# Weighted down biases as one rounded pass over a stack of 72 rows

**Profile.** One profiled execution on the slowest core, in us unless ns is written; L12 is line 12 of the kernel. 1 busy time (PEld: TensorE's weight loads), 2 busy tenths in 40 slices (PEclk: granted clock), 3 DMA queues, 4 the chain that ended last, 5 costly groups with the idle time before them and its releaser, 6 DMA issues.

```text
span 578.8 us, 9893 instructions
## 1 busy us (share of the span) xinstructions
PE 538.7 (93%) x3594; PEld 332.5 (57%) x3594; DVE 484.8 (84%) x922; ACT 454.0 (78%) x724; POOL 225.2 (39%) x189
## 2 busy tenths in 40 slices
PE   4879999999999999999999999989999999999985
PEld 3645556655565655755566555656557565665542
DVE  4799797998879897997979989799888989699871
ACT  2775788887887878878888878879788788897771
POOL 6684432543235331544226432354224532154200
PEclk9998999999999999999999999999999999999995
DMA  6860007100061003500072000720025000620000
GB/s 187 292 239 18 4 1 255 57 1 3 33 233 46 3 2 133 178 1 3 2 236 75 1 3 2 255 56 2 2 62 221 12 2 2 194 100 1 4 1 19
DMA packets 27377, 42.56 MB, mean 74 GB/s; under 512 B 2504, under 2 KB 17920, under 8 KB 25152
## 3 DMA queue, kind: packets, MB, share of 16 engines
q1 hardware_dynamic: 27040, 41.77, 21.9%
q10 hardware_dynamic: 288, 0.16, 0.1%
HBM read 26.82 MB, written 2.25 MB: 50 GB/s over the span
## 4 chain that ended last, share of the span: by engine, by line
PE 60%; DVE 17%; ACT 15%; issue 6%; DMA 1%; SPq 1%; POOL 0%; ACTq 0%; DVEq 0%; POOLq 0%
PE y L428 15%; PE gate_up L370 8%; PE gate_up L372 7%; PE gate_up L371 7%; ACT probs L686 6%; PE values_misc L474 5%; DVE row_max L901 5%; DVE u_buf L891 3%; DVE probs L910 3%; PE values_misc L444 3%; DVE row_max L902 3%; PE scores L444 2%; PE values_misc L485 2%; DVE s_buf L896 2%; PE scores L463 2%
## 5 line engine op out<-in xcount | busy, mean ns | idle before, releaser
L1081 POOL TENSOR_TENSOR aw_buf<-s_buf,comb_all 128x512 f32<-128x512 f32 x128 | 168.2, 1314 | 257.4 <-DVE s_buf L896 179.7
L428 PE MATMUL y<-aw_buf,dn_t 128*128 128x512 f32 x256 | 138.2, 632 | 0.0
L370 PE MATMUL gate_up<-xn_hi,gu_lo 128*128 128x512 f32 x256 | 131.6, 514 | 4.8 <-ACT s_buf L662 3.3
L686 ACT ACTIVATE probs<-probs 128x768 f32<-128x768 f32 x128 | 106.6, 844 | 17.6 <-DVE probs L910 17.6
L896 DVE SCALAR_TENSOR_TENSOR s_buf<-s_buf,u_buf 128x512 f32<-128x512 f32 x128 | 111.8, 873 | 4.3
L662 ACT ACTIVATE s_buf<-gate_up,gate_bias 128x512 f32<-128x512 f32 x128 | 87.6, 685 | 23.2 <-PE gate_up L372 18.8
L372 PE MATMUL gate_up<-xn_hi,gu_hi 128*128 128x512 f32 x256 | 101.3, 396 | 0.0
L371 PE MATMUL gate_up<-xn_lo,gu_hi 128*128 128x512 f32 x256 | 101.0, 394 | 0.0
L668 ACT ACTIVATE u_buf<-gate_up,up_bias 128x512 f32<-128x512 f32 x128 | 87.7, 685 | 2.5 <-PE gate_up L372 2.5
L910 DVE TENSOR_TENSOR probs<-scores,bias 128x768 f32<-128x768 f32 x64 | 60.7, 949 | 16.5 <-PE scores L463 16.4
L632 ACT COPY values_misc<-bias 128x768 f32<-128x768 f32 x64 | 51.4, 804 | 24.4 <-DVE row_max L902 22.1
(11 more groups left out here) (116 smaller groups left out, 679.3 us busy)
## 6 DMA issues: line engine op xcount, KB each, us to landing
comb_all<-comb_dram SPq DMA_DIRECT2D x16, 1024.0 KB, 6.8
q_rows<-qk_hi SPq DMA_DIRECT2D x16, 256.0 KB, 6.0
k_rows<-qk_hi SPq DMA_DIRECT2D x16, 256.0 KB, 6.0
x_in<-in_x SPq DMA_DIRECT2D x8, 256.0 KB, 3.2
probs<-in_gu_t SPq DMA_DIRECT2D x8, 256.0 KB, 5.1
bias<-dist_dram SPq DMA_DIRECT2D x4, 512.0 KB, 6.1
q_rows<-qk_lo SPq DMA_DIRECT2D x8, 256.0 KB, 6.0
k_rows<-qk_lo SPq DMA_DIRECT2D x8, 256.0 KB, 5.5
```

What stands on the lines that cost most here:

```text
L370: nc.tensor.matmul(dst, lo, rhs_hi, start=True, stop=False)
L428: nc.tensor.matmul(Y.ps[:], dn_t[:, k, :], aw_buf[:, k % AW_SLOTS, :], start=False, stop=False).then_inc(slot_free, 1)
L686: nc.scalar.activation(p, p, ACT.Exp).then_inc(probs_ready, 1)
L1081: nc.gpsimd.tensor_tensor(aw_buf[:, k % AW_SLOTS, :], s_buf[:, k % SU_SLOTS, :], comb_all[:, k // 2, :], ALU.mult).then_inc(weighted, 1)
```

**Old kernel.**

| what | value |
|---|---|
| median of three runs | 578.77 us |
| profiled execution, its own time | 580.64 us |
| span in the profile | 578.8 us |
| mean granted TensorE clock | 0.987 |
| PE busy | 538.7 us (93%) |
| VectorE busy | 484.8 us (84%) |
| ScalarE busy | 454.0 us (78%) |
| GpSimd busy | 225.2 us (39%) |
| chain that ended last | PE 60%, VectorE 17%, ScalarE 15%, issue 6% |

**Task.**

```python
topk_logits, topk_idx = jax.lax.top_k(logits, 4)
topk_w = jax.nn.softmax(topk_logits)
combine = zeros((N, 8)).at[arange(N)[:, None], topk_idx].set(topk_w)
...
act = (up + 1.0) * gate * sigmoid(1.702 * gate)
out = einsum('nei,edi->ned', act, down_proj) + down_proj_bias
y = einsum('ned,ne->nd', out, combine)
x = x + attention(xn) + y
```

**Patch.** The bias product's two operands become stacks of 72 rows in float32r. Rows 0 to 7, 32 to 39 and 64 to 71 hold the biases' high parts, their remainders, and the high parts again; against them stand the weights' high parts, the same again, and the weights' remainders; the other rows are zero. VectorE forms the weights' remainders where tokens lie on partitions, ahead of the transposes, which then take 72 columns. GpSimd clears the stacks at the start and splits the biases in tile 0; the biases are loaded three times, and earlier.

```diff
+STACK = 64 + EXPERTS
...
-        dn_bias = sb("dn_bias", [EXPERTS, P])
+        dn_bias_raw = sb("dn_bias_raw", [STACK, P])
+        dn_bias = sb("dn_bias", [STACK, P], F32R)
...
-        combine = sb("combine", [P, TILES, EXPERTS])
-        comb_t = sb("comb_t", [EXPERTS, T])
+        combine = sb("combine", [P, TILES, 96])
+        combine_hi = sb("combine_hi", [P, TILES, EXPERTS], F32R)
+        comb_t = sb("comb_t", [STACK, T], F32R)
...
             load_gu(1)
+            sp.wait_ge(stack_zero, 1)
+            for r in range(0, STACK, 32):
+                load("dn_bias", dn_bias_raw[r:r + EXPERTS, :], ins["dn_bias"])
             load("v_w", wv[:], ins["wv"])
...
-            load("late_w", dn_bias[:], ins["dn_bias"])
...
-                    mm = nc.tensor.transpose(M1.ps[0:EXPERTS, q * P:q * P + P], combine[:, q, :], ident[:])
+                    mm = nc.tensor.transpose(M1.ps[0:STACK, q * P:q * P + P], combine[:, q, 0:STACK], ident[:])
...
                         pe.wait_ge(loaded["dn"], 16)
-                        pe.wait_ge(loaded["late_w"], 16 * 2)
+                        pe.wait_ge(loaded["late_w"], 16)
+                        pe.wait_ge(dn_bias_split, 1)
...
-                nc.scalar.copy(comb_t[:], M1.ps[0:EXPERTS, :]).then_inc(M1.free, 1)
+                nc.scalar.copy(comb_t[:], M1.ps[0:STACK, :]).then_inc(M1.free, 1)
...
             def combine_weights():
+
                 needs("total_inv")
-                nc.vector.tensor_tensor(combine[:], kept[:].rearrange("p (q e) -> p q e", q=TILES),
-                                        total_inv[:].unsqueeze(2).broadcast_to([P, TILES, EXPERTS]),
-                                        ALU.mult).then_inc(combine_ready, 1)
+                two = [P, TILES, 2, EXPERTS]
+                kept_q = kept[:].rearrange("p (q e) -> p q e", q=TILES)
+                nc.vector.tensor_tensor(combine_hi[:], kept_q, total_inv[:].unsqueeze(2).broadcast_to([P, TILES, EXPERTS]), ALU.mult)
+                gives("combine", nc.vector.tensor_tensor(combine[:, :, 0:64].rearrange("p q (s e) -> p q s e", s=2)[:, :, :, 0:EXPERTS],
+                                                         kept_q.unsqueeze(2).broadcast_to(two),
+                                                         total_inv[:].unsqueeze(2).unsqueeze(3).broadcast_to(two), ALU.mult))
+                needs("combine")
+                nc.vector.tensor_tensor(combine[:, :, 64:STACK], combine[:, :, 0:EXPERTS], combine_hi[:].bitcast(F32),
+                                        ALU.subtract).then_inc(combine_ready, 1)
...
+            def split_dn_bias():
+
+                pool.wait_ge(loaded["dn_bias"], 16 * 3)
+                nc.gpsimd.tensor_copy(dn_bias[:], dn_bias_raw[:]).then_inc(dn_bias_hi, 1)
+                pool.wait_ge(dn_bias_hi, 1)
+                nc.gpsimd.tensor_tensor(dn_bias[32:32 + EXPERTS, :], dn_bias_raw[32:32 + EXPERTS, :],
+                                        dn_bias[32:32 + EXPERTS, :].bitcast(F32), ALU.subtract).then_inc(dn_bias_split, 1)
+                pool.wait_ge(dn_bias_split, 1)
...
             nc.gpsimd.memset(minus_half[:], -0.5).then_inc(pool_step, 1)
+            nc.gpsimd.memset(dn_bias_raw[:], 0.0).then_inc(stack_zero, 1)
+            nc.gpsimd.memset(combine[:], 0.0).then_inc(stack_zero, 1)
...
                     if t == 0 and k == 3:
                         repeat_bias(3)
+                        pool.wait_ge(bias_whole, NG)
+                        split_dn_bias()
```

More of the change, by code:

```diff
@@ L175, in build_layer @@
         BANKS = [GATE, UP, *S, PV, Y, M0, M1]
-        loaded = {n: sem(n + "_loaded") for n in ("attn_w", "first", "router", "ffn_bias", "v_w", "late_w", "dn", "hot", "x", "x_res",
+        loaded = {n: sem(n + "_loaded") for n in ("attn_w", "first", "router", "ffn_bias", "v_w", "late_w", "dn", "dn_bias", "hot", "x", "x_res",
                                                   *(f"gu{c}" for c in range(8)), *(f"bias{g}" for g in range(NG)))}
@@ L188, in build_layer @@
         shifted_ready, exps_ready, combine_ready = sem("shifted_ready"), sem("exps_ready"), sem("combine_ready")
+        stack_zero, dn_bias_hi, dn_bias_split = sem("stack_zero"), sem("dn_bias_hi"), sem("dn_bias_split")
         comb_stored, comb_loaded = sem("comb_stored"), [sem("comb_low_loaded"), sem("comb_high_loaded")]
@@ L957, in _ @@
             invert_total()
+            dve.wait_ge(stack_zero, 2)
             combine_weights()
```

**Outcome.** New time over old: 1.0068, so slower.

The kernel after takes 583.07 us (median of 20 executions, 580.28 to 586.80); the kernel before, on the same chip, takes 579.03 us (20 executions, 576.70 to 580.97). The ratio is 1.0068, with a 95% interval of 1.0053 to 1.0084: 4.0 us slower. The mean granted TensorE clock of the 20 executions after lies between 0.974 and 0.987, with a median of 0.983, and time goes with it for the most part: the two at 0.974 and 0.975 took 586.80 and 586.39 us, the two at 0.987 took 581.96 and 581.93 us. The profiled execution took 581.96 us and shows a span of 580.1 us at 0.984, so it is one of the milder ones.

The account below looks back on a forecast made before the run. Where the change acts, VectorE and behind it ScalarE were taken to end last, not TensorE. From 578.77 us, 0.8 us gained and 0.2 us lost in start-up gave 578.2 us, range 576.4 to 579.6.

Parts of the forecast that it names:

- The saving would not shorten the later tiles: Later tiles: ScalarE waits 2.39 us for VectorE's row maxima, TensorE then idles 0.59 us, so the shorter product mostly doesn't count.
- The VectorE operations added for the weights would fit into a gap: Attention weights: three operations instead of one, estimated 0.4 to 0.6 us more, against 0.68 us free before ScalarE's step.
- The product of the weighted biases: Tile 0's chain: 1.16 us in float32, about 0.24 us rounded; TensorE loses up to 0.9 us per tile.
- 0.2 us for the start-up: Start-up: allowance of 0.2 us lost for two extra GpSimd clears, three loads and the split of the biases.
- A shorter product only makes that idle time longer: Later tiles, behind the product: TensorE's 0.59 us idle until ScalarE's copy just grows, so no gain was counted there.
- The way to the slower side: Longer weights overrun their gap by 0.3 us, or run into GpSimd's next operation, in seven tiles: about 580.5 us; slower 0.13.
- The way to the faster side: TensorE's earlier arrival moves the waits behind it, some 0.5 us per tile: about 574.5 us; faster by over 0.2%, 0.27.
- The gain of 0.6 to 0.9 us forecast for tile 0: Tile 0, where the bias product is on the chain of waits: the only gain counted, 0.6 to 0.9 us.

**Why the prediction was wrong.**

The prediction was 578.2 us, in a range of 576.4 to 579.6, with 0.60 on a time within 0.2% of before. The kernel took 583.07 us, 0.68% over the kernel before.

**The main cause** of the loss is that the TensorE time saved in tiles 1 to 7 became idle time (1.27 us instead of 0.59 us in tile 2), and that behind it the granted clock falls to half in some tiles of some executions. With the change kept and that idle time taken up by spare products, the loss shrank from 0.68% to 0.25 to 0.28%; what is left stays open.

**What held.** The saving would not shorten the later tiles, because TensorE waits there for ScalarE's copy of the next score biases, and that for VectorE's row maxima: the wait of ScalarE is 2.40 us after, 2.39 us before. The VectorE operations added for the weights would fit into a gap: the step of ScalarE behind them kept its distance of 1.74 us.

**What was mis-sized.** The product of the weighted biases, which opens each tile's Y, was to shrink from 1.16 us to about 0.24 us, by up to 0.9 us. In tile 2 it shrank from 1.00 to 0.34 us, by 0.66 us. The 1.16 us was read in tile 0 (43.61 to 44.77 us), where the clock of the kernel before itself fell to half in the middle of the product:

```profile
44.00:48.00 4.00, 4.00 (x7) 1.51 (x5) 3.96 (x10) 1.42 (x2) 1.50 (x1) 0.57 0.24 66
```

So the sum read a price out of a stretch at half clock, and did not ask what makes the clock fall. Its 0.2 us for the start-up was an allowance that no run measured by itself.

**The step that failed** was that in the later tiles the saving would cost nothing: "A shorter product only makes that idle time longer". It does, by 0.68 us in tile 2 (0.59 to 1.27 us), but "only" is wrong: idle time of TensorE isn't free here. The sum gave that idle time no price: it took its durations from the one profile before, at a mean clock of 0.987, and held the clock fixed. After the change the mean clock has a median of 0.983 over 20 executions; the kernel before has 0.990 in each of two later sets of 20 and 19. In the profiled execution it fell to 1.2 GHz in tile 1, right behind idle times of 1.30 and 0.48 us; the two down products that follow took 2.07 us instead of 1.12, and that tile lost 1.59 us, while the tiles at full clock kept their pace to 0.1 us. With the shorter product alone the same fall stood in tile 3 and cost 1.60 us. Of the eight profiled executions, the three with an idle time of 1.2 to 1.5 us there show two such falls in tiles 1 to 6, and the five with 0.6 us or less show none. Filling the idle time gave back 0.40 to 0.43%, some 2.3 to 2.5 us: one to two falls per execution, as an estimate from these two prices.

The Trainium skill, "TensorE: Matmul & The Clock Gate", section "Part 1: The HAM clock gate", says that "the default state is throttled, and activity releases the throttle." The same page of the Trainium skill, section "A second HAM failure mode: psum-queue depth-cycling", tells of another kernel in which short idle spells between groups of products make the clock swing. By these a kernel with less TensorE work in a wait can be slower, and this case's traces agree in some tiles: the clock is 0.66 in the stretch behind the gap in tile 1, and 1.00 behind the same gap in tile 2.

**The cause is shown from both sides.** With the shorter product alone (8 rows, the remainders left out) and none of the added VectorE operations, the kernel took 584.06 us, 0.88% over the kernel before. With the product left out it took 586.28 us, 1.09% over by the recorded ratio, although TensorE did the least work. With the whole change and three spare passes ahead of the product, so that the idle time was 0.58 us again, it took 580.63 us, 0.25% over; with the three passes inside the wait instead, 580.67 us. The mean clock came back with it, from a median of 0.983 to 0.988 and 0.987. The added work and the earlier arrival of TensorE were in that last kernel unchanged, so neither is the cause of the greater part.

**What was wrong in the rivals.** The way to the slower side was put down to VectorE's longer weights overrunning their gap, at about 580.5 us (its own terms, 578.2 and seven times 0.3, give 580.3); they didn't. The way to the faster side, TensorE's earlier arrival moving the waits behind it, didn't come either: ScalarE's wait is 2.40 us after and 2.39 us before. The clock was in no rival. The gain of 0.6 to 0.9 us forecast for tile 0 looks right, since tile 0 ends 0.66 us earlier, but the profiled executions before and after both have a stretch at half clock in tile 0, at different places, so the gain can't be put down to the product alone. Two kernels held their clock in tile 0: with the whole change and the spare passes ahead of the product it ended at 99.98 us, and with the product left out, and nothing added, at 99.02 us.

**What stays open.** Every kernel with the gap filled is still 0.23 to 0.28% over the kernel before, one of them without the added VectorE operations; for the one with five passes (0.23%) the interval reaches no change. About 1 us of this is lost at an equal clock: filled kernels took 577.77 to 577.96 us at a mean clock of 0.996, and the kernel before 576.66 to 576.99 us at 0.995 to 0.996. The traces show 0.3 to 0.5 us of it between the ends of tiles 0 and 6. What causes it, the fill itself or something else, was not found.

**What to carry to other kernels.**

Before shortening TensorE's work in a stretch where another engine ends the wait, look at what the saved time becomes: if it lengthens a gap of TensorE, the next products may run at half clock, as they did here in tile 1, and a kernel that does less can take longer. Judge such a change by the mean granted clock of many executions, not by one profile, and compare times at an equal clock as well. To shorten first the wait that ends last (here the 2.4 us for VectorE's row maxima), or to give the freed time work that is wanted anyway, suggests itself; neither was tried here. A term that "costs nothing because it is hidden" should be checked against the clock rows of the profile like any other.

**What the runs showed of the hardware.**

Two idle times of TensorE, 1.30 and 0.48 us with 0.44 us of products between them, stood ahead of a fall of the clock to half in one tile, while the same pattern (1.27 and 0.49 us) left it at full in the next tile of the same execution. A program's time then spreads: 20 executions after the change lie between 580.28 and 586.80 us, against 576.70 to 580.97 us before it, and the kernel without the product either took 579.79 us or over 586 us. In tile 2 of every trace one VectorE operation that reads two tiles of SBUF takes 1.64 to 1.66 us ahead of this wait's row maxima, where most of its kind take 0.69 us; before and after the change it runs beside a GpSimd operation that began 0.3 us earlier. It stands on the way to the end of the 2.4 us wait; what the wait would be without it was not tried. The Trainium skill, "SBUF — State Buffer", section "Who interferes with whom", has it that a VectorE instruction with two SBUF inputs contends with a GpSimd instruction that reads SBUF; the traces agree, at 0.95 to 0.96 us lost in that operation.
